# Layer 2 of an eight-core transformer block: query projection and attention context written as six products of 128 columns instead of four of 128 and 256

## The chip, the cores and the metric

The kernel runs on all 8 cores of one Trainium2 chip. Every core runs the same program on data of its own: each of the 4 sequences of 256 tokens is split into two tiles of 128 tokens, and two cores share a sequence, each being responsible for the output of one tile. The time is that of the device in microseconds, from launch to end, of the slowest core; lower is better.

## The reference, cut to what matters

Three layers work on x of shape 4 x 256 x 256: a block of causal attention with a mixture of experts (16 experts and a shared one), then a linear attention with cumulative sums, and then the first block again with the same weights. The change concerns the attention inside the third of these, which this document, like the change, calls the second layer (`L == 1` in the code; the linear attention in between is `gla`).

```python
def _L0_ffn_ref(hidden_states, ln1_w, ln2_w, wq, wk, wv, wo, ...):
    h = rmsnorm(x, ln1_w)
    q = (h @ wq).reshape(b, s, H, HD)        # H = 16 heads of HD = 128
    k = (h @ wk).reshape(b, s, H, HD)
    v = (h @ wv).reshape(b, s, H, HD)
    scores = jnp.einsum('bqhd,bkhd->bhqk', q, k) / np.sqrt(HD)
    scores = jnp.where(causal, scores, -1e9)
    attn = jax.nn.softmax(scores, axis=-1)
    ao = jnp.einsum('bhqk,bkhd->bqhd', attn, v).reshape(b, s, H * HD) @ wo
    x = x + ao
    h = rmsnorm(x, ln2_w)
    ...                                      # gating, experts, shared expert

x = x + 0.5 * _L0_ffn_ref(_layernorm(x), ...)
x = x + _L0_attn_ref(_layernorm(x), ...)
x = x + 0.5 * _L0_ffn_ref(_layernorm(x), ...)
```

## The kernel before, in words

**Three passes for one product.** Every operand is kept as a pair: a high part, rounded to fp32r (`hTh`, `QKh`, `Vh`, `PTh`, `Ch`, `ring_h`), and a low part, the rest (`hTl`, `QKl`, `Vl`, `PTl`, `Cl`, `ring_l`). A product is the sum of three passes on TensorE: low by high, high by high, high by low. Results stand in PSUM (`bank`); ScalarE (ACT) copies a result into the high part, and VectorE (DVE) then subtracts that from the PSUM value to get the low part. `product` issues the three passes as plain matmuls, in an order chosen with `late`, and `rest` is a semaphore that stands ahead of the last pass, which needs the low part that comes late.

**The form that the change touches.** `product_beside` merges two of the passes: a matmul of 128 columns with the low stationary part goes to one PSUM region (`main`), and then one matmul of 256 columns with the high stationary part streams the high and the low moving part side by side, the first half adding to `main` and the second half to a region beside it. What reads the result must add the two regions.

**Two layers, different widths.** In layer 1 (`L == 0`) a core computes queries of both its tiles (256 columns). In layer 2 (`L == 1`) it needs only its own tile, so a head's query is 128 columns, its keys 256 and the context 128.

**The order of the work** is written out by hand for each engine and kept in step by semaphores. The steady step of layer 2's attention, one for each head, is on TensorE: transpose the probabilities of head j-1 (L1156, two matmuls), scores of head j (L1145, three), query and key projection of head j+1 (`project_qk`: four matmuls of lines L1055 and L1061, then six of L1044), context of head j-1 (`context`: four, L1055 and L1061), value projection (`project_v`, six of L1044) and output projection of head j-2 (`project_out`, L1189, three). There are 13 such full steps (j = 2 to 14); before them stand the products of the first heads, after them a last step without a query projection, then the context and output of the last head, and the residual. `keep_warm` issues matmuls of zeros (L1084) at places where TensorE would wait. The low parts on DVE are `qk_low` (L715, L723), `context_low` (L765, L768), `v_low` (L704) and `probsT_low` (L758); the softmax is `masked_scores` (L733) on DVE, the exponential on ACT (L509), and `normalise` (L745, L750) on DVE. Two scores matmuls wait for `qk_ready`, which the last instruction of `qk_low` raises; the second part of `project_out` waits for `ctx_ready`, which `context_low` raises. The step of head 3 also holds `residual` (L682) on DVE.

The weights stream in through SyncE's DMA queue, are rounded by ACT (L480) or POOL (L417), and POOL makes their low parts (L422).

Of the kernel before, what the change touches and what calls it, by code (L numbers as in the profile page):

```python
# [18 lines left out]
F32 = mybir.dt.float32  # L19
# [3 lines left out]
ALU = mybir.AluOpType  # L23
# [4 lines left out]
P = 128  # L28
NB, S, D = 4, 256, 256
TILES, DC = S // P, D // P  # L30
# [125 lines left out]
def program(nc, x_in, att_in, gu_in, dn_in, gate_in, ln_in, ident_in, mask_in, sums_in, out):  # L156
    ctx = ExitStack()
    with ctx:
# [62 lines left out]
        def qk_bank(g): return bank[g % 2]  # L221
# [421 lines left out]
        def _(dve):  # L643
            v = nc.vector
            steps = [0]

            def link(instruction):

                steps[0] += 1
                instruction.then_inc(dve_step, 1)  # L650
                dve.wait_ge(dve_step, steps[0])

            def wrote(instruction):

                steps[0] += 1
                instruction.then_inc(dve_step, 1)
                return steps[0]
# [49 lines left out]
            def attention(L):  # L707
                qn, qkn = len(QUERY_TILES[L]) * P, len(QUERY_TILES[L]) * P + S

                def qk_low(j):  # L710
                    g = H * L + j
                    a = 512 * (g % 2)
                    dve.wait_ge(qk_hi, g + 1)
                    def less(o, n):
                        return v.tensor_tensor(QKl[:, a + o:a + o + n], qk_bank(g)[:, o:o + n],  # L715
                                               QKh[:, a + o:a + o + n].bitcast(F32), ALU.subtract)
                    if L == 0:
                        less(0, qkn).then_inc(qk_ready, 1)
                    else:
                        q_rest = wrote(less(0, P))  # L720
                        less(P, S)
                        dve.wait_ge(dve_step, q_rest)
                        v.tensor_tensor(QKl[:, a:a + P], qk_bank(g)[:, qkn:qkn + P],  # L723
                                        QKl[:, a:a + P].bitcast(F32), ALU.add).then_inc(qk_ready, 1)

                def masked_scores(j):

# [33 lines left out]
                def context_low(j):  # L761
                    g = H * L + j
                    a = S * (g % 2)
                    dve.wait_ge(ctx_hi, g + 1)
                    link(v.tensor_tensor(Cl[:, a:a + qn], ctx_bank[:, 0:qn], Ch[:, a:a + qn].bitcast(F32),  # L765
                                         ALU.subtract))
                    own = Cl[:, a + qn - P:a + qn]
                    v.tensor_tensor(own, bank[6][:, qn:qn + P], own.bitcast(F32), ALU.add).then_inc(ctx_ready, 1)  # L768

                qk_low(0)  # L770
                if L == 0:
# [262 lines left out]
        def _(pe):  # L1034
# [30 lines left out]
            def beside(both, a):  # L1065

                return both[:, :].rearrange("p (k n) -> p k n", k=2)[:, :, a:a + P]

            def hT(c, a, n):
                return hTh[:, S * c + a:S * c + a + n], hTl[:, S * c + a:S * c + a + n]  # L1070

            def part(pair, a, n):
                return pair[0][:, a:a + n], pair[1][:, a:a + n]
# [40 lines left out]
            def attention(L):  # L1114
# [3 lines left out]
                def project_qk(j):  # L1118
                    g = H * L + j
                    rest = wait_hT_high((0, 3)[L], OWN) if j == 0 else None  # L1120
                    w = weights("att", L, "qk", j)
                    after(pe, qk_ready, g - 1)
                    o = qk_bank(g)
                    if L == 0:
                        product(o[:, 0:qn], [(part(w, P * c, P), hT(c, q0, qn)) for c in range(DC)],
                                late=1, rest=rest)
                    else:
                        product_beside(o, 0, qn + S, [(part(w, P * c, P), beside(hT_both, S * c + q0))
                                                      for c in range(DC)], rest=rest)
                    product(o[:, qn:qn + S], [(part(w, D + P * c, P), hT(c, 0, S)) for c in range(DC)])\  # L1130
                        .then_inc(qk_done, 1)

# [27 lines left out]
                def context(j):  # L1160

                    g = H * L + j
                    p = j // 2
                    pe.wait_ge(pt_hi, g + 1)
                    rest = (pt_ready, g + 1)
                    pe.wait_ge(v_ready, v_made_both(L, p))
                    after(pe, ctx_ready, g)
                    def values(t): return part((Vh, Vl), 512 * (p % 2) + 256 * t + HD * (j % 2), HD)
                    def pt(a, n): return part((PTh, PTl), 384 * (g % 2) + a, n)
                    def pt_beside(a): return beside(PT_both, 384 * (g % 2) + a)  # L1170
                    if L == 0:
                        product(ctx_bank[:, 0:S], [(values(0), pt(0, S))], stop=False, late=1, rest=rest)
                        product_beside(bank[6], P, S, [(values(1), pt_beside(S))], start=False)\
                            .then_inc(ctx_done, 1)
                    else:
                        product_beside(bank[6], 0, P, [(values(t), pt_beside(P * t)) for t in range(TILES)],
                                       rest=rest).then_inc(ctx_done, 1)

                def project_out(j):
                    g = H * L + j  # L1180
# [280 lines left out]
```

## Time and profile before

| | |
|---|---|
| median of 3 runs | 282.24 us (280.98 to 282.77) |
| profiled execution, its own time | 282.54 us |
| span of the slowest core (core 1) in it | 280.5 us (the 8 cores: 273.9 to 280.5) |
| TensorE (PE) matmuls, core 1 | busy 261.8 us, 93% |
| weight loads (PEld) | 239.2 us, 85% |
| VectorE (DVE) | 211.1 us, 75% |
| ScalarE (ACT) | 157.2 us, 56% |
| GpSimd (POOL) | 170.9 us, 61% |
| layer 2's attention, first query product to residual | 184.18 to 241.90 us, 57.7 us |

The span is that of the slowest core, from its first to its last instruction; the time of the execution is 2.0 us longer. PE stands for matmuls and PEld for the weight loads ahead of them; both are drawn as overlapping bars, so their busy shares say that there was work, not that the array ran at its peak. All rows below are of core 1.

### The profile page before, as it was taken

The numbers are of one execution on the slowest core, as the hardware profiler recorded it, in microseconds if no ns is written. First come the engines' busy times: TensorE is split into PE (matmuls) and PEld (weight loads), VectorE is DVE, ScalarE is ACT, GpSimd is POOL, SyncE is SP. The second block draws the span as 40 slices with busy tenths as digits, with TensorE's granted clock in tenths as the row PEclk, the third lists the DMA queues.
The fourth block names the chain that finished last, engine by engine and source line by source line (L and its number), as shares of the span: only waits on it lengthen the run. The fifth ranks groups of instructions, "written<-read, shape, count | busy, mean of one in ns | idle before, by whom it ended". The sixth has DMA issues, their size and how long they took to land.

```text
span 280.5 us, 5602 instructions; the slowest of 8 cores (273.9 to 280.5 us)
## 1 busy us (share of the span) xinstructions
PE 261.8 (93%) x1865; PEld 239.2 (85%) x1865; DVE 211.1 (75%) x702; ACT 157.2 (56%) x403; POOL 170.9 (61%) x144
## 2 busy tenths in 40 slices
PE   8599999999998977999999989999999999979995
PEld 2398899999996766999999966588999998669995
DVE  3878888787876799555567988759888888589543
ACT  2339768787773453666545733236666775435451
POOL 0647799999945338697633744021999994146460
PEclk9689999999999979799999999999999999997999
DMA  5634565656663045445532360000445556033200
GB/s 121 199 76 126 148 188 156 187 176 186 179 174 112 2 112 152 147 140 165 150 82 68 114 153 0 2 6 32 120 147 157 171 164 185 4 112 112 58 0 19
DMA packets 16155, 32.29 MB, mean 115 GB/s; under 512 B 2048, under 2 KB 2816, under 8 KB 16128
## 3 DMA queue, kind: packets, MB, share of 16 engines
q1 hardware_dynamic: 15408, 31.53, 39.3%
q10 hardware_dynamic: 720, 0.41, 0.6%
q8 instruction: 15, 0.25, 0.3%
q14 instruction: 12, 0.10, 0.1%
HBM read 31.80 MB, written 0.13 MB: 114 GB/s over the span
## 4 chain that ended last, share of the span: by engine, by line
PE 54%; DVE 30%; ACT 7%; issue 3%; POOL 3%; DMA 2%; SPq 0%; DVEq 0%; ACTq 0%
PE bank L1044 35%; PE bank L1189 4%; ACT bank L509 4%; PE bank L1145 3%; PE bank L1084 3%; DVE QK L715 3%; DVE work L750 3%; PE bank L1255 2%; DVE bank L733 2%; DVE rt L367 2%; DVE work L831 2%; PE bank L1156 2%; DVE Vl L704 2%; DVE Cl L768 2%; PE bank L1061 1%
## 5 line engine op out<-in xcount | busy, mean ns | idle before, releaser
L422 POOL TENSOR_TENSOR ring_l<-raw,ring_h 128x512 fp32r<-128x512 f32 (+1 forms) x82 | 114.8, 1414 | 67.2 <-ACT ring_h L480 65.6
L480 ACT ACTIVATE ring_h<-raw 128x512 fp32r<-128x512 f32 (+1 forms) x67 | 45.0, 690 | 1.4 <-DMA raw<-att_dram 1.4
L1044 PE MATMUL bank<-ring_h,hT 128*128 128x256 f32 (+1 forms) x200 | 36.3, 304 | 0.0
L509 ACT ACTIVATE bank<-bank,nmax 128x256 f32<-128x256 f32 (+1 forms) x48 | 19.7, 410 | 25.2 <-DVE nmax L733 25.2
L824 DVE SCALAR_TENSOR_TENSOR work<-work,bank 128x192 f32<-128x192 f32 (+2 forms) x54 | 15.7, 333 | 23.3 <-ACT work L564 23.2
L422 POOL TENSOR_TENSOR kept_l<-raw,kept_h 128x768 fp32r<-128x768 f32 (+2 forms) x18 | 29.4, 1642 | 3.5 <-ACT kept_h L480 2.8
L1044 PEld LDWEIGHTS bank<-ring_h,hT 128*128 128x128 f32 x200 | 30.8, 192 | 0.0
L1044 PE MATMUL bank<-kept_h,hT 128*128 128x384 f32 (+2 forms) x144 | 29.4, 327 | 0.0
L1044 PE MATMUL bank<-hT,ring_h 128*128 128x256 f32 x192 | 28.9, 288 | 0.0
L1084 PE MATMUL bank<-zeros 128*128 128x512 bf16 x85 | 25.3, 430 | 1.2 <-DVE zeros L954 1.2
L1044 PEld LDWEIGHTS bank<-hT,ring_h 128*128 128x128 f32 x192 | 25.9, 196 | 0.0
L564 ACT ACTIVATE work<-bank,half_rstd 128x384 f32<-128x384 f32 (+2 forms) x27 | 14.8, 554 | 19.2 <-PE bank L1044 12.3
L1145 PE MATMUL bank<-QK 128*128 128x128 f32 (+1 forms) x144 | 25.3, 299 | 0.1
L1044 PEld LDWEIGHTS bank<-kept_h,hT 128*128 128x128 f32 x144 | 24.8, 199 | 0.0
L571 ACT ACTIVATE PT<-bank 128x384 fp32r<-128x384 f32 (+1 forms) x27 | 12.6, 467 | 21.5 <-PE bank L1255 21.4
L715 DVE TENSOR_TENSOR QK<-bank,QK 128x512 fp32r<-128x512 f32 (+2 forms) x48 | 20.8, 460 | 3.4 <-ACT QK L500 3.4
L1044 PE MATMUL bank<-ring_l,hT 128*128 128x256 f32 (+1 forms) x100 | 22.8, 310 | 0.0
L500 ACT ACTIVATE QK<-bank 128x512 fp32r<-128x512 f32 (+1 forms) x32 | 17.4, 544 | 6.1 <-PE bank L1044 6.0
L750 DVE TENSOR_SCALAR work<-bank,rinv 128x256 f32<-128x256 f32 (+1 forms) x48 | 19.6, 437 | 1.4 <-DVE rinv L745 0.3
L1044 PE MATMUL bank<-hT,ring_l 128*128 128x256 f32 x96 | 20.1, 291 | 0.0
L1145 PEld LDWEIGHTS bank<-QK 128*128 128x128 f32 x144 | 19.2, 190 | 0.7 <-DVE QK L723 0.5
L733 DVE CUSTOM_DVE_ANT_0 bank<-bank,mask 128x256 f32<-128x256 f32 (+1 forms) x48 | 17.7, 396 | 2.7 <-PE bank L1145 2.6
(159 smaller groups left out, 630.3 us busy)
## 6 DMA issues: line engine op xcount, KB each, us to landing
raw<-att_dram SPq DMA_DIRECT2D x68, 256.0 KB, 2.8
raw<-gu_dram SPq DMA_DIRECT2D x18, 384.0 KB, 3.4
raw<-dn_dram SPq DMA_DIRECT2D x10, 384.0 KB, 3.5
raw<-gu_dram SPq DMA_DIRECT2D x4, 256.0 KB, 2.9
raw<-gu_dram SPq DMA_DIRECT2D x2, 352.0 KB, 3.9
raw<-dn_dram SPq DMA_DIRECT2D x2, 256.0 KB, 2.8
X<-x_dram SPq DMA_DIRECT2D x2, 128.0 KB, 3.2
mask<-mask_dram ACTq DMA_DIRECT2D x1, 192.0 KB, 6.8
```

The source lines that it names most:

```text
L422: nc.gpsimd.tensor_tensor(lo, raw_place(n), hi.bitcast(F32), ALU.subtract)\
L480: nc.scalar.activation(place(piece)[0], raw_place(n), ACT.Copy).then_inc(act_rounded, 1)
L500: nc.scalar.activation(QKh[:, 512 * (g % 2):512 * (g % 2) + qkn], qk_bank(g)[:, 0:qkn], ACT.Copy).then_inc(qk_hi, 1)
L509: last = nc.scalar.activation(score_bank(g)[:, a:b], score_bank(g)[:, a:b], ACT.Exp, bias=nmax[:, q:q + 1], scale=-1.0, accum_out=rsum[:, ...
L564: nc.scalar.activation(tanh_t[u % 2][:, 0:width(u)], gate_bank(u), ACT.Tanh, scale=half_rstd[:, t:t + 1])\
L715: return v.tensor_tensor(QKl[:, a + o:a + o + n], qk_bank(g)[:, o:o + n], QKh[:, a + o:a + o + n].bitcast(F32), ALU.subtract)
L733: return v.tensor_tensor_reduce(out=score_bank(g)[:, a:b], in0=score_bank(g)[:, a:b], in1=added[:, a:b], scale=-SCALE, scalar=3.0e38, op0= ...
L750: last = v.tensor_scalar(probs[g % 2][:, a:b], score_bank(g)[:, a:b], rinv[:, q:q + 1], None, ALU.mult)
L824: made = [wrote(v.scalar_tensor_tensor(tanh_t[u % 2][:, o], tanh_t[u % 2][:, o], 1.0, gate_bank(u)[:, o], ALU.add, ALU.mult)) for o in halves]
L1044: last = nc.tensor.matmul(o, a, b, start=start and n == 0, stop=stop and n == len(hi + lo) - 1, skip_group_check=not (start and stop))
L1084: nc.tensor.matmul(idle[:, :], zeros[:, 0:P], zeros[:, :], start=True, stop=True)
L1145: last = nc.tensor.matmul(score_bank(g)[:, a:a + keys], part(qk, P * m, P)[q], part(qk, qn, keys)[k], start=n == 0, stop=q == 1, skip_grou ...
```

## The change: what it does

In layer 2 alone, the query projection and the context become plain three-pass products: six matmuls of 128 columns into one PSUM region, where there were two of 128 and two of 256 into two regions. DVE then has nothing to add: the low part of query and keys is one subtraction of 384 columns instead of three instructions, and the low part of the context one instruction instead of two with a wait between them. In both products the semaphore `rest` now stands behind four matmuls, where it stood behind two. Layer 1 runs the same instructions as before.

```diff
                     dve.wait_ge(qk_hi, g + 1)
-                    def less(o, n):
-                        return v.tensor_tensor(QKl[:, a + o:a + o + n], qk_bank(g)[:, o:o + n],
-                                               QKh[:, a + o:a + o + n].bitcast(F32), ALU.subtract)
-                    if L == 0:
-                        less(0, qkn).then_inc(qk_ready, 1)
-                    else:
-                        q_rest = wrote(less(0, P))
-                        less(P, S)
-                        dve.wait_ge(dve_step, q_rest)
-                        v.tensor_tensor(QKl[:, a:a + P], qk_bank(g)[:, qkn:qkn + P],
-                                        QKl[:, a:a + P].bitcast(F32), ALU.add).then_inc(qk_ready, 1)
+                    v.tensor_tensor(QKl[:, a:a + qkn], qk_bank(g)[:, 0:qkn], QKh[:, a:a + qkn].bitcast(F32),
+                                    ALU.subtract).then_inc(qk_ready, 1)
...
-                    link(v.tensor_tensor(Cl[:, a:a + qn], ctx_bank[:, 0:qn], Ch[:, a:a + qn].bitcast(F32),
-                                         ALU.subtract))
-                    own = Cl[:, a + qn - P:a + qn]
-                    v.tensor_tensor(own, bank[6][:, qn:qn + P], own.bitcast(F32), ALU.add).then_inc(ctx_ready, 1)
+                    low = v.tensor_tensor(Cl[:, a:a + qn], ctx_bank[:, 0:qn], Ch[:, a:a + qn].bitcast(F32),
+                                          ALU.subtract)
+                    if L == 0:
+                        link(low)
+                        own = Cl[:, a + qn - P:a + qn]
+                        low = v.tensor_tensor(own, bank[6][:, qn:qn + P], own.bitcast(F32), ALU.add)
+                    low.then_inc(ctx_ready, 1)
...
-                    if L == 0:
-                        product(o[:, 0:qn], [(part(w, P * c, P), hT(c, q0, qn)) for c in range(DC)],
-                                late=1, rest=rest)
-                    else:
-                        product_beside(o, 0, qn + S, [(part(w, P * c, P), beside(hT_both, S * c + q0))
-                                                      for c in range(DC)], rest=rest)
+                    product(o[:, 0:qn], [(part(w, P * c, P), hT(c, q0, qn)) for c in range(DC)],
+                            late=1, rest=rest)
...
-                        product_beside(bank[6], 0, P, [(values(t), pt_beside(P * t)) for t in range(TILES)],
-                                       rest=rest).then_inc(ctx_done, 1)
+                        product(ctx_bank[:, 0:P], [(values(t), pt(P * t, P)) for t in range(TILES)],
+                                late=1, rest=rest).then_inc(ctx_done, 1)
```

The order of instructions on TensorE in one full step of layer 2's attention, before; the names are out<-moving, stationary, then the shape of the result and the number of matmuls:

```order
L1156 MATMUL bank4<-ident,work 128x128 x2
L1145 MATMUL bank3<-QK 128x256 x3
L1055 MATMUL bank0<-hT,ring_l 128x128 x2
L1061 MATMUL bank0<-hT,ring_h 128x2x128 x2
L1044 MATMUL bank0<-hT,ring_h 128x256 x4
L1044 MATMUL bank0<-hT,ring_l 128x256 x2
L1055 MATMUL bank6<-PT,Vl 128x128 x2
L1061 MATMUL bank6<-PT,Vh 128x256 x2
```

The same stretch after the change, where the lines have other numbers (L1038 is the plain `product`):

```order
L1146 MATMUL bank4<-ident,work 128x128 x2
L1135 MATMUL bank3<-QK 128x256 x3
L1038 MATMUL bank0<-hT,ring_l 128x128 x2
L1038 MATMUL bank0<-hT,ring_h 128x128 x4
L1038 MATMUL bank0<-hT,ring_h 128x256 x4
L1038 MATMUL bank0<-hT,ring_l 128x256 x2
L1038 MATMUL bank6<-PT,Vl 128x128 x2
L1038 MATMUL bank6<-PT,Vh 128x128 x4
```

Nothing has moved in order; in the query and in the context product two matmuls of 256 columns have become four of 128, so that the step holds 32 matmuls where it held 28.

On DVE the rows of one full step before, from the normalised probabilities to the next mask:

```order
L750 TENSOR_SCALAR work<-bank3,rinv 128x256 [waits probsT_done,dve_step]
L715 TENSOR_TENSOR QK<-bank0,QK 128x128 [waits qk_hi]
L715 TENSOR_TENSOR QK<-bank0,QK 128x256
L723 TENSOR_TENSOR QK<-bank0,QK 128x128 [waits dve_step]
L765 TENSOR_TENSOR Cl<-bank6,Ch 128x128 [waits ctx_hi]
L768 TENSOR_TENSOR Cl<-bank6,Cl 128x128 [waits dve_step]
L704 TENSOR_TENSOR Vl<-bank5,Vh 128x256 [waits v_hi]
L733 ISA bank2,nmax<-bank2,mask 128x256 [waits scores_done]
```

And after:

```order
L741 TENSOR_SCALAR work<-bank3,rinv 128x256 [waits probsT_done,dve_step]
L714 TENSOR_TENSOR QK<-bank0,QK 128x384 [waits qk_hi]
L756 TENSOR_TENSOR Cl<-bank6,Ch 128x128 [waits ctx_hi]
L704 TENSOR_TENSOR Vl<-bank5,Vh 128x256 [waits v_hi]
L724 ISA bank2,nmax<-bank2,mask 128x256 [waits scores_done]
```

Three instructions and both waits of DVE for itself (`dve_step`) behind the subtractions are gone; the rest stands in the same order.

## Rows read from the trace of the kernel before

**Rows 1.** The page: its first line, and the granted TensorE clock in 40 slices.

```profile
span 280.5 us, 5602 instructions; the slowest of 8 cores (273.9 to 280.5 us)
...
PEclk9689999999999979799999999999999999997999
```

**Rows 2.** Windows: layer 2's attention in five pieces (busy us and instructions, clock, DMA).

```profile
184.18:190.27 6.09, 5.89 (x45) 5.27 (x44) 4.10 (x16) 2.66 (x8) 1.90 (x2) 1.00 0.17 41
190.27:191.98 1.71, 1.22 (x6) 0.84 (x7) 1.65 (x6) 0.77 (x2) 0.00 (x0) 1.00 0.02 6
191.98:235.79 43.81, 43.61 (x366) 43.12 (x365) 37.89 (x145) 30.86 (x90) 36.78 (x35) 1.00 0.49 142
235.79:238.59 2.80, 2.49 (x16) 1.65 (x15) 2.37 (x10) 1.46 (x5) 0.00 (x0) 1.00 0.48 144
238.59:241.90 3.31, 3.20 (x17) 2.16 (x18) 1.44 (x5) 0.66 (x2) 0.00 (x0) 1.00 0.03 7
```

**Rows 3.** Timeline of PE, one full step (start, us, engine, line, out<-in).

```profile
216.01 0.38 PE L1156 MATMUL bank<-ident,work 128*128 128x128 f32 x2
...
216.59 0.34 PE L1055 MATMUL bank<-hT,ring_l 128*128 128x128 f32 x2
216.76 0.45 PE L1061 MATMUL bank<-hT,ring_h 128*128 128x256 f32 x2
217.05 0.64 PE L1044 MATMUL bank<-hT,ring_h 128*128 128x256 f32 x4
...
217.77 0.34 PE L1055 MATMUL bank<-PT,Vl 128*128 128x128 f32 x2
...
219.32 0.27 PE L1156 MATMUL bank<-ident,work 128*128 128x128 f32 x1
```

**Rows 4.** Timeline of PEld, the weight loads of the same step.

```profile
215.91 0.24 PEld L1156 LDWEIGHTS bank<-ident,work 128*128 128x128 f32 x2
216.12 0.42 PEld L1145 LDWEIGHTS bank<-QK 128*128 128x128 f32 x3
216.47 0.31 PEld L1055 LDWEIGHTS bank<-hT,ring_l 128*128 128x128 f32 x2
216.71 0.30 PEld L1061 LDWEIGHTS bank<-hT,ring_h 128*128 128x128 f32 x2
216.94 0.55 PEld L1044 LDWEIGHTS bank<-hT,ring_h 128*128 128x128 f32 x4
```

**Rows 5.** Timeline of PEld behind the attention: the gating product, matmuls of 16 columns.

```profile
245.78 0.53 PEld L1044 LDWEIGHTS bank<-gwh,hT 128*128 128x128 f32 x4
246.23 0.30 PEld L1044 LDWEIGHTS bank<-kept_l,hT 128*128 128x128 f32 x2
```

**Rows 6.** Groups of DVE in layer 2's attention (count, busy us, mean ns, idle before).

```profile
L715 DVE TENSOR_TENSOR QK<-bank,QK 128x256 fp32r<-128x256 f32 x16 | 6.6, 415 | 0.0
...
L768 DVE TENSOR_TENSOR Cl<-bank,Cl 128x128 fp32r<-128x128 f32 x16 | 4.7, 292 | 0.6
L715 DVE TENSOR_TENSOR QK<-bank,QK 128x128 fp32r<-128x128 f32 x16 | 4.5, 283 | 1.7 <-ACT QK L500 1.7
...
L723 DVE TENSOR_TENSOR QK<-bank,QK 128x128 fp32r<-128x128 f32 x16 | 4.5, 281 | 0.0
L745 DVE RECIPROCAL rinv<-rsum 128x1 f32<-128x1 f32 x16 | 2.6, 163 | 5.0 <-ACT bank L509 5.0
...
L682 DVE TENSOR_SCALAR Y<-X,mv,scales 128x256 f32<-128x256 f32 x1 | 0.6, 593 | 0.0
```

**Rows 7.** Timeline: TensorE's waits at the start and the end.

```profile
187.38 0.30 PEld L1145 LDWEIGHTS bank<-QK 128*128 128x128 f32 x2 [0.34 <-DVE QK L723]
...
238.59 0.20 PEld L1156 LDWEIGHTS bank<-ident,work 128*128 128x128 f32 x2 [0.58 <-DVE work L750]
...
239.96 0.30 PEld L1061 LDWEIGHTS bank<-PT,Vh 128*128 128x128 f32 x2 [0.16 <-DVE PT L758]
...
241.13 0.29 DVE L768 TENSOR_TENSOR Cl<-bank,Cl 128x128 fp32r<-128x128 f32 x1
```

## The prediction

> **What bounds the kernel now.** I read the windows first: the stretch that the change touches runs from 184.18 to 241.90 us on the slowest core, and most of it is the 13 full steps, 43.81 us, in which TensorE's matmuls are busy for 43.61 us and the granted clock is 1.00 [rows 2]. Busy bars overlap, so this alone doesn't say that TensorE has no room. The spacing does. In the timeline of one step the transposes start at 216.01 and those of the next step at 219.32, 3.31 us [rows 3]. Six matmuls of 256 columns follow each other from 217.05 to 217.77, 0.12 us each [rows 3]. The step has 18 of those (three scores, six key, six value, three output): 2.16 us. The query product of two and two takes from 216.47 to 216.94 in the weight loads and from 216.59 to 217.05 in the matmuls, 0.46 to 0.47 us [rows 3, 4], and the context product is the same form: 0.93 us for both. The two transposes take 215.91 to 216.12, 0.21 us [rows 4]. The sum is 3.30 us, all of the step. TensorE is full, back to back, and has nothing in which more work could hide.
>
> DVE is nearly as tight. It is the engine that the chain of waits runs through here, since it too comes round once in 3.3 us, but its only regular idle time is the wait for ACT's exponential, 5.0 us over the 16 heads, some 0.3 a step [rows 6]. So the two engines run in lockstep: 13 steps of 3.30 us would be 42.9 us and the windows show 43.81, so about 0.9 us is stall. Its source is DVE: in the step of head 3 it also makes the residual's input, 0.59 us (L682) [rows 6], and since it has no slack it needs the next steps to catch up, in which TensorE waits for `qk_ready`.
>
> **Part 1, matmuls: two of 256 columns become four of 128, twice a step.** The columns streamed are the same, 768 a product. What decides is how closely matmuls of 128 columns can follow each other when each brings its own weights. In the query product of before four loads take 0.47 us; if the two that stand under 256 columns take 0.12 each, the two of 128 columns take 0.11 each [rows 3, 4]. Two other places say that this is the weight load's own pace and not the stream's: the transposes, also 128 columns, are 0.105 apart [rows 4], and the gating product's matmuls of only 16 columns follow each other at (246.23 - 245.78) / 4 = 0.11 [rows 5]. Eight times fewer columns buy nothing, so the floor is the load. Six matmuls then cost 6 x 0.11 = 0.66 where four cost 0.46: +0.20 us for a product, +0.40 for a step, and a step becomes 3.70 us. For the 13 full steps that is 26 products, +5.3 us. The bounds: 0.105 (the transposes) gives 0.63, +0.17 a product against 0.46, +4.4 us; 0.12 (the pace under 256 columns) gives 0.72, +0.26, +6.8 us. I take 0.11, the value that two of the rows give. That six matmuls now add to the same 128 columns in a row costs nothing extra, as the gating product adds six times to the same 16 columns at 0.11.
>
> **Part 2, DVE.** Query and keys: subtractions of 128 columns (283 ns) and 256 (415 ns) and an addition of 128 (281 ns) become one subtraction of 384. From 128 to 256 columns adds 132 ns, so 384 take about 0.55 us: 0.43 us less. Context: the addition (292 ns) goes with the wait ahead of it [rows 6]. DVE has then some 0.6 to 0.7 us less to do in a step in which TensorE needs 0.4 more, so it has about a microsecond of slack and is out of the bound. What is late next is TensorE itself. The gain in the full steps is only the stall: the residual's 0.59 us disappears in the slack, and 0.9 us come back. ACT and POOL have the same instructions as before in longer steps; POOL is busy for 36.78 of 43.81 us [rows 2], so it isn't the next bound.
>
> **Part 3, the ends, where TensorE waits and DVE is on the path.** In the first two pieces (7.80 us [rows 2]) the scores of head 0 wait 0.34 us for the addition of L723 [rows 7]. Removing it brings `qk_ready` about 0.28 us forward; the query product of head 1 costs +0.20 there, but mostly inside that wait. The query product and the context of head 0 also cost nothing on the path: the merged form waits for a low part behind two matmuls, as the last context does for 0.16 us [rows 7], and now four matmuls stand ahead of that wait. The query product of head 2 stands ahead of a wait for the first probabilities, which these 0.20 us only fill. If the cover of these four products were gone it would cost 0.8 us. I take -0.3 us for these pieces, with bounds of -0.5 and +0.3. In the last step TensorE waits 0.58 us for the probabilities [rows 7]; the context's +0.20 lies inside that, and DVE gets to the last mask sooner by about an addition, 0.29 us less its overlap: -0.2. The last piece is a pure chain: the context product loses the 0.16 us wait and gains 0.20 of matmuls of which the first four fill it, -0.15; the addition of L768 (292 ns and the gap for its wait, 0.32) is gone, -0.3: together -0.45 [rows 7].
>
> **The sum.** +5.3 - 0.9 - 0.3 - 0.2 - 0.45 = +3.4 us. Nothing ahead of 184.18 changes, and what follows 241.90 starts from the same event with the same queues, so it is only moved. The profiled execution, 282.54 us with a span of 280.5 [rows 1], becomes some 286.0; it is 0.3 above the median, so for the median I forecast 282.24 + 3.4 = **285.6 us**. With the bounds of part 1 and 3 the theory spans +2.3 (0.105, everything else as taken) to +5.5 (0.12 and nothing gained at the start): 284.5 to 287.7. If the 0.9 us of stall also stayed, 0.11 gives 286.5.
>
> **Rivals.**
> *The short matmuls overlap better in a row of six.* In the timeline of single matmuls the pair of L1055 and the first of L1061 start within 216.59 and 216.76, 0.085 apart on average, less than the 0.11 of their loads; only the two of 256 columns behind them (to 217.05) make the group slow, 0.145 each [rows 3]. If 0.085 were the pace of a longer row, a product would be 0.51 us, +0.05, 26 products +1.3, less the gains of 1.85: -0.6, 281.7 us. Against it: the weight loads, which come first, don't show 0.085 anywhere, and the 16-column row has six in a row at 0.11 [rows 5]. The Trainium skill has a figure that speaks for this side ("TensorE: Matmul & The Clock Gate", section "Back-to-back issue gap": a stream of load and matmul pairs at 128 columns runs at about 81 ns each). By that a product would be 0.49 us, the step 0.06 longer, and the kernel about 1 us faster than now; the trace's 0.11 disagrees with it.
>
> *The load is hidden entirely, and the kernel gets faster.* This decides from the point where six matmuls take less than 0.46 + 0.07 = 0.53 us, since the gains outside are 1.85 us over 26 products. The price at the other end is a stream bound of about 0.06 us for 128 columns, half of the 0.12 for 256: 0.36 us, -0.10 a product, -2.6 and -1.85, 277.8 us, with DVE then close to the bound again. No row shows two consecutive loads closer than 0.105.
>
> *The clock falls.* The same columns would be spread over a longer time. In all the pieces here the granted clock is 1.00 and stays there even in the last piece, half of which is waits [rows 2]; elsewhere the page shows slices at 0.6 to 0.9 [rows 1]. Time spent at the lower of its two levels (1.2 GHz instead of 2.4) inside the full steps would cost about half of itself; six microseconds of it would add 3 us: 288.6.
>
> *DVE is what bounds, and the matmuls are hidden*: then the step would shrink by DVE's 0.6 us. The sum of 3.30 us of matmuls in a step of 3.30 excludes it.
>
> **How the numbers follow.** The load's pace with all the terms as taken (284.5 to 287.7): 0.72. The same with the stall not given back (286.5): 0.08. Partial overlap (281.7): 0.08. Full overlap (277.8): 0.05. Clock (288.6): 0.07. The range of 8 in 10 leaves out the two overlaps and most of the clock: 283.3 to 287.8. A measurement of this kernel can tell about 1%, 2.8 us, from no change. Slower by more: about 0.8 of the first case, all of the second and of the clock, 0.73. Faster by more: the full overlap, 0.05. The rest, 0.22, is within 1%.
>
> **What the profile after would show.** Right: transposes 3.70 us apart in the full steps, the six loads of a query product over 0.66 us, no TensorE wait for the query's low part in the full steps, including the one with the residual; DVE idle for about a microsecond a step, and now waiting for scores from TensorE; 47.9 to 48.2 us for the 13 steps where 43.81 were; the last piece near 2.9 us instead of 3.31. Wrong in part 1: steps other than 3.70 with TensorE still back to back. Wrong in part 2: TensorE waiting for DVE. What would overturn the forecast is a row of six loads closer than 0.09 us.

## The result and the profile after

| | before | after |
|---|---|---|
| first timing, median | 282.5 us (4 runs) | 285.77 us (4 runs) |
| ratio | | 1.0147, 95% interval 1.0076 to 1.0219 |
| timed again later, in more rounds | 283.05 us (17 runs) | 284.98 us (6 runs) |
| ratio | | 1.0113, 95% interval 1.0067 to 1.0160 |
| profiled execution, slowest core | 280.5 us (core 1) | 284.2 us (core 2) |

The changed kernel is slower, by some 1.1 to 1.5%. The forecast was 285.6 us, +3.4. Executions of before in which the cores of one die ran slower (up to 301 us) are in its medians and not in the ratios.

The page of the changed kernel, its first line and the granted clock; they answer to [rows 1]:

```profile
span 284.2 us, 5678 instructions; the slowest of 8 cores (280.8 to 284.2 us)
...
PEclk9999999999999997899999999999999999999999
```

The windows of the same five pieces, on core 2 (stretch, length, then busy us of PE, PEld, DVE, ACT and POOL, clock, DMA); they answer to [rows 2]:

```profile
184.12:190.16 6.04, 6.04 (x52) 5.80 (x50) 3.58 (x12) 2.66 (x8) 1.91 (x2) 1.00 0.12 43
190.16:191.79 1.63, 1.16 (x10) 0.92 (x9) 1.57 (x5) 0.77 (x2) 0.00 (x0) 1.00 0.00 1
191.79:240.00 48.21, 48.21 (x418) 48.21 (x418) 34.43 (x106) 32.52 (x90) 36.65 (x35) 1.00 0.50 134
240.00:242.64 2.64, 2.34 (x17) 1.78 (x16) 1.90 (x7) 1.46 (x5) 0.00 (x0) 1.00 0.15 58
242.64:245.57 2.93, 2.93 (x19) 2.21 (x20) 0.86 (x3) 0.66 (x2) 0.00 (x0) 1.00 0.00 0
```

Three things stand in these rows. The 13 full steps went from 43.81 to 48.21 us and TensorE is now busy in all of them. The four pieces around them got shorter. DVE is busy for 34.43 us of the longer stretch where it was for 37.89 of the shorter: idle for 1.06 us a step instead of 0.46. The granted clock stayed at 1.00, the higher level. Since core 2 reached this stretch as core 1 had in the run before (184.12 against 184.18), and the rest is equal (from 245.57 to the end of the span 38.6 us, before 38.6), the two spans differ by this stretch alone: 3.7 us.

The timeline of PE's weight loads in one full step after the change; it answers to [rows 4]:

```profile
217.66 0.24 PEld L1146 LDWEIGHTS bank<-ident,work 128*128 128x128 f32 x2
217.87 0.42 PEld L1135 LDWEIGHTS bank<-QK 128*128 128x128 f32 x3
218.22 0.31 PEld L1038 LDWEIGHTS bank<-hT,ring_l 128*128 128x128 f32 x2
218.45 0.99 PEld L1038 LDWEIGHTS bank<-hT,ring_h 128*128 128x128 f32 x8
219.37 0.31 PEld L1038 LDWEIGHTS bank<-hT,ring_l 128*128 128x128 f32 x2
219.61 0.31 PEld L1038 LDWEIGHTS bank<-PT,Vl 128*128 128x128 f32 x2
219.84 0.53 PEld L1038 LDWEIGHTS bank<-PT,Vh 128*128 128x128 f32 x4
220.29 0.30 PEld L1038 LDWEIGHTS bank<-ring_l,hT 128*128 128x128 f32 x2
...
221.37 0.25 PEld L1146 LDWEIGHTS bank<-ident,work 128*128 128x128 f32 x2
```

The context's six loads take from 219.61 to 220.29, 0.68 us or 0.113 each. The query's two and eight loads hold four of 256 columns (keys): 218.22 to 219.37 is 1.15 us, less 4 x 0.12, leaves 0.67 for six. Transposes stand 3.71 us apart (217.66 to 221.37). The forecast had 0.66 and 3.70.

DVE's groups in the same stretch after the change (count, busy us, mean ns, idle time before and what ended it); they answer to [rows 6]:

```profile
L714 DVE TENSOR_TENSOR QK<-bank,QK 128x384 fp32r<-128x384 f32 x16 | 8.9, 557 | 3.4 <-ACT QK L500 2.1
...
L704 DVE TENSOR_TENSOR Vl<-bank,Vh 128x256 fp32r<-128x256 f32 x15 | 6.4, 424 | 6.5 <-ACT Vh L492 6.3
...
L682 DVE TENSOR_SCALAR Y<-X,mv,scales 128x256 f32<-128x256 f32 x1 | 0.8, 783 | 0.0
```

The subtraction of 384 columns takes 557 ns (0.55 was forecast). The new idle time stands ahead of the value's low part, 6.5 us in all, ended by ACT's high part: what DVE now waits for in the steps is ACT's copy of the values, not the scores.

The last piece after the change, the weight loads of PE; it answers to [rows 7]:

```profile
242.64 0.20 PEld L1146 LDWEIGHTS bank<-ident,work 128*128 128x128 f32 x2 [0.64 <-DVE work L741]
...
243.55 0.30 PEld L1038 LDWEIGHTS bank<-PT,Vl 128*128 128x128 f32 x2 [0.18 <-ACT PT L518]
243.77 0.54 PEld L1038 LDWEIGHTS bank<-PT,Vh 128*128 128x128 f32 x4
...
244.99 0.19 PEld L1179 LDWEIGHTS bank<-ring_h,Ch 128*128 128x128 f32 x1
245.15 0.19 PEld L1179 LDWEIGHTS bank<-ring_h,Cl 128*128 128x128 f32 x1
```

The wait of 0.16 us for the probabilities' low part in the middle of the context product is gone, and so is the wait for the second addition ahead of the last output matmul.

### The profile page after: what moved, and what is told of

The parts are those of the page before. It is cut to its first block, busy times and chain, and to the rows that moved or that the text cites. A ratio compares the mean times of both kernels' runs of the same rounds, so it can differ in the third digit from the quotient of the medians.

```text
span 284.2 us, 5678 instructions; the slowest of 8 cores (280.8 to 284.2 us)
## 1 busy us (share of the span) xinstructions
PE 264.0 (93%) x1925; PEld 241.7 (85%) x1929; DVE 205.1 (72%) x654; ACT 159.0 (56%) x403; POOL 170.6 (60%) x144
## 4 chain that ended last, share of the span: by engine, by line
PE 56%; DVE 18%; POOL 10%; DMA 6%; ACT 6%; issue 3%; DVEq 0%; ACTq 0%
PE bank L1038 38%; POOL ring_l L422 5%; PE bank L1078 5%; DMA raw<-att_dram 4%; PE bank L1135 3%; PE bank L1179 3%; POOL kept_l L422 3%; PE bank L1245 2%; DVE rt L367 2%; DVE work L825 2%; PE bank L1146 2%; DVE ry L373 2%; DMA raw<-dn_dram 2%; ACT bank L509 1%; DVE cw L864 1%
## 5 line engine op out<-in xcount | busy, mean ns | idle before, releaser
L1038 PE MATMUL bank<-ring_h,hT 128*128 128x256 f32 (+1 forms) x200 | 36.8, 307 | 0.0
L1038 PE MATMUL bank<-hT,ring_h 128*128 128x256 f32 (+1 forms) x256 | 36.1, 284 | 0.0
L1038 PEld LDWEIGHTS bank<-hT,ring_h 128*128 128x128 f32 x256 | 32.2, 191 | 0.0
L1038 PEld LDWEIGHTS bank<-ring_h,hT 128*128 128x128 f32 x200 | 31.3, 194 | 0.0
L1038 PE MATMUL bank<-kept_h,hT 128*128 128x384 f32 (+2 forms) x144 | 28.0, 316 | 0.0
L1038 PE MATMUL bank<-hT,ring_l 128*128 128x256 f32 (+1 forms) x128 | 24.9, 277 | 1.0 <-POOL ring_l L422 1.0
L1078 PE MATMUL bank<-zeros 128*128 128x512 bf16 x81 | 23.9, 424 | 1.4 <-DVE zeros L948 1.2
L1038 PE MATMUL bank<-ring_l,hT 128*128 128x256 f32 (+1 forms) x100 | 23.7, 319 | 0.2 <-POOL ring_l L422 0.2
L1038 PEld LDWEIGHTS bank<-kept_h,hT 128*128 128x128 f32 x144 | 23.4, 189 | 0.0
L714 DVE TENSOR_TENSOR QK<-bank,QK 128x512 fp32r<-128x512 f32 (+1 forms) x32 | 19.8, 619 | 3.4 <-ACT QK L500 2.1
L1038 PEld LDWEIGHTS bank<-hT,ring_l 128*128 128x128 f32 x128 | 19.8, 190 | 1.7 <-ACT hT L469 1.2
L1245 PE MATMUL bank<-ident,work 128*128 128x128 f32 x75 | 13.2, 282 | 8.2 <-DVE work L825 4.7
L724 DVE CUSTOM_DVE_ANT_0 bank<-bank,mask 128x256 f32<-128x256 f32 (+1 forms) x48 | 17.8, 398 | 4.0 <-PE bank L1135 2.7
```

Source lines behind the costliest of these rows:

```text
L714: v.tensor_tensor(QKl[:, a:a + qkn], qk_bank(g)[:, 0:qkn], QKh[:, a:a + qkn].bitcast(F32), ALU.subtract).then_inc(qk_ready, 1)
L724: return v.tensor_tensor_reduce(out=score_bank(g)[:, a:b], in0=score_bank(g)[:, a:b], in1=added[:, a:b], scale=-SCALE, scalar=3.0e38, op0= ...
L1038: last = nc.tensor.matmul(o, a, b, start=start and n == 0, stop=stop and n == len(hi + lo) - 1, skip_group_check=not (start and stop))
L1078: nc.tensor.matmul(idle[:, :], zeros[:, 0:P], zeros[:, :], start=True, stop=True)
L1245: last = nc.tensor.transpose(turned[:, P * n:P * n + P], hid_t[u % 2][:, a:a + P], ident[:, :])
```

## The experiments

The pieces are read on the slowest core of each kernel's profile. The first is counted from the last transpose of the norm to the first transposes of probabilities (183.10 to 190.27 before), the second to the next transposes; then follow the 13 full steps, the last step and the last piece. The eight cores of a run agree within 0.2 us in the sum, in the mixed kernel within 0.3, as said below. Single executions of one kernel differ by more than a percent (the kernel before took from 280.0 to 283.7 us in the later rounds), so where a run below has one execution its time is given for the record, and the argument rests on the pieces.

| us | first | second | 13 steps | last step | last piece | sum |
|---|---|---|---|---|---|---|
| before | 7.17 | 1.71 | 43.81 | 2.80 | 3.31 | 58.8 |
| after | 7.12 | 1.63 | 48.21 | 2.64 | 2.93 | 62.5 |
| query only | 7.12 | 1.70 | 45.57 | 2.64 | 3.31 | 60.3 |
| query of 64 columns | 7.12 | 1.64 | 48.20 | 2.64 | 2.92 | 62.5 |
| DVE kept | 7.38 | 1.63 | 48.51 | 2.64 | 3.25 | 63.4 |
| no additions | 6.92 | 1.71 | 43.08 | 2.64 | 2.99 | 57.3 |
| residual early | 7.17 | 1.71 | 43.16 | 2.79 | 3.31 | 58.1 |
| keys in halves | 8.75 | 1.69 | 50.99 | 2.64 | 3.32 | 67.4 |
| mixed, queries 0 to 2 | 7.11 | 1.64 | 42.83 | 2.66 | 2.93 | 57.2 |
| mixed, query 0 | 7.16 | 1.65 | 43.08 | 2.66 | 2.93 | 57.5 |

**1. One of the two products alone.** The context of the kernel before is put back into the changed one:

```diff
-                        product(ctx_bank[:, 0:P], [(values(t), pt(P * t, P)) for t in range(TILES)],
-                                late=1, rest=rest).then_inc(ctx_done, 1)
+                        product_beside(bank[6], 0, P, [(values(t), pt_beside(P * t)) for t in range(TILES)],
+                                       rest=rest).then_inc(ctx_done, 1)
```

> Only the query projection of layer 2 is in the plain form of six matmuls of 128 columns (with one subtraction of 384 columns on DVE); the context keeps its two and two matmuls and its addition. If a short matmul costs 0.11 us because of its weight load and TensorE is the only bound, the full step is half way between 3.30 and 3.70: 3.50 us, 45.5 us for the 13 steps. If DVE still bounds something (it has lost 0.4 us of its 0.6), some steps are longer than 3.50, above all the one with the residual. If the extra time came from the context product (fresh probabilities, waits) and not from the number of short matmuls, the step is near 3.3.

One execution took 283.06 us (before, on the same chip: 283.64). Its windows, the 13 steps:

```profile
191.08:236.65 45.57, 45.56 (x392) 45.42 (x391) 37.55 (x120) 31.52 (x90) 36.79 (x35) 1.00 0.48 140
```

The steps are 3.49 to 3.50 us, but the residual's is 3.72 (3.70 to 3.71 on the other cores, whose 13 steps take 45.7 us). So half the short matmuls bring half the price, as the load theory says. In the step of the residual TensorE still loses 0.22 us, in the context product, ahead of the matmuls that need the low part of the probabilities: two loads that are 0.23 us elsewhere take 0.45.

```profile
199.91 0.31 PEld L1046 LDWEIGHTS bank<-PT,Vl 128*128 128x128 f32 x2
200.36 0.30 PEld L1052 LDWEIGHTS bank<-PT,Vh 128*128 128x128 f32 x2
```

**2. Load or stream.** In the changed kernel the query product streams 64 of its 128 columns; the queries of the other 64 tokens are left out, so its output is not the layer's:

```diff
-                    product(o[:, 0:qn], [(part(w, P * c, P), hT(c, q0, qn)) for c in range(DC)],
+                    n = qn if L == 0 else qn // 2
+                    product(o[:, 0:n], [(part(w, P * c, P), hT(c, q0, n)) for c in range(DC)],
                             late=1, rest=rest)
```

> The changed kernel, but the query products of layer 2 stream only the first 64 of their 128 columns; the queries of the other half of the tokens are left out. If the weight load sets the pace of a short matmul, nothing changes: step 3.70 us, 48.2 us for the 13 steps, query loads still 0.11 apart. If the stream sets it (time in proportion to the columns), the six query matmuls fall from 0.66 to about 0.33 us and the step to 3.37 us. If half of it is overlap, the step is between, about 3.5 us.

One execution took 285.34 us. The windows of the 13 steps and the loads of a step:

```profile
191.04:239.24 48.20, 48.20 (x418) 48.20 (x418) 34.42 (x106) 32.54 (x90) 36.62 (x35) 1.00 0.45 135
```

```profile
217.46 0.31 PEld L1038 LDWEIGHTS bank<-hT,ring_l 128*128 128x128 f32 x2
217.69 0.99 PEld L1038 LDWEIGHTS bank<-hT,ring_h 128*128 128x128 f32 x8
218.61 0.30 PEld L1038 LDWEIGHTS bank<-hT,ring_l 128*128 128x128 f32 x2
```

Half the columns change nothing, not by 0.01 us a step: 217.46 to 218.61 is the same 1.15 us. The price of a short matmul doesn't depend on its columns. All matmuls here bring a full load of 128 x 128 weights, so that the price is the load's, and not some other fixed cost of a pair of load and matmul, fits all rows but was not tested by itself: no run varied the weights.

**3. The same price elsewhere.** In the kernel before, the key product is issued as two products of 128 columns:

```diff
-                    product(o[:, qn:qn + S], [(part(w, D + P * c, P), hT(c, 0, S)) for c in range(DC)])\
-                        .then_inc(qk_done, 1)
+                    halves = range(0, S, P) if L else (0,)
+                    n = P if L else S
+                    for a in halves:
+                        last = product(o[:, qn + a:qn + a + n],
+                                       [(part(w, D + P * c, P), hT(c, a, n)) for c in range(DC)])
+                    last.then_inc(qk_done, 1)
```

> The kernel before, but each key product of layer 2 is issued as two products of 128 columns, twelve short matmuls instead of six of 256 columns; nothing else changes. If a short matmul costs a load of 0.11 us whatever it stands beside, the key product goes from 0.72 to 1.32 to 1.34 us: a step of 3.30 becomes 3.90, and the 13 steps 50.5 to 51 us (12 of them, since the last full step has a key product too: all 13). If the price seen in the changed kernel came from accumulating into one region or from the query and context products alone, the step is nearer to 3.3.

One execution took 290.77 us. The loads of a key product, and the windows of the 13 steps:

```profile
214.10 0.53 PEld L1044 LDWEIGHTS bank<-hT,ring_h 128*128 128x128 f32 x4
214.55 0.30 PEld L1044 LDWEIGHTS bank<-hT,ring_l 128*128 128x128 f32 x2
214.78 0.53 PEld L1044 LDWEIGHTS bank<-hT,ring_h 128*128 128x128 f32 x4
215.22 0.30 PEld L1044 LDWEIGHTS bank<-hT,ring_l 128*128 128x128 f32 x2
215.45 0.30 PEld L1055 LDWEIGHTS bank<-PT,Vl 128*128 128x128 f32 x2
```

```profile
193.44:244.43 50.99, 50.99 (x444) 50.87 (x443) 39.84 (x146) 32.06 (x90) 36.56 (x35) 1.00 0.46 129
```

Twelve loads take 1.35 us, 0.1125 each, in two PSUM regions and with the key weights: the price belongs to the number of matmuls, whatever they add to. The steps are 3.90 to 3.91 us but for the first (4.11).

**4. DVE's work put back.** The changed kernel's matmuls, with as many instructions on DVE as before:

```diff
-                    v.tensor_tensor(QKl[:, a:a + qkn], qk_bank(g)[:, 0:qkn], QKh[:, a:a + qkn].bitcast(F32),
-                                    ALU.subtract).then_inc(qk_ready, 1)
...
+                        q_rest = wrote(less(0, P))
+                        less(P, S)
+                        dve.wait_ge(dve_step, q_rest)
+                        less(0, P).then_inc(qk_ready, 1)
```

> The matmuls of the changed kernel, but DVE issues as many instructions in layer 2 as before: query and keys in three with its own wait, context in two with its own wait; the last of each repeats the subtraction of its 128 columns instead of adding a second region. If TensorE alone bounds the full steps of the changed kernel, they stay at 3.70 us (48.2 us for 13, the step with the residual included, since DVE then needs 3.30 of 3.70 and catches up 0.40 a step), and only the ends get longer: about 0.3 us in the last piece and 0.1 to 0.2 before the first transposes. If dropping DVE's work was what kept the result down to +3.3 us inside the steps, then 0.6 us a step comes back and they are longer than 3.70, 3.9 or more.

One execution took 287.83 us. Eleven of the steps stay at 3.70 to 3.71 us. Two don't: the first is 3.97, and the one behind the residual's is 3.76; the residual's own is 3.71. The loads where the first step stalls:

```profile
193.12 0.19 PEld L1147 LDWEIGHTS bank<-QK 128*128 128x128 f32 x1
193.48 0.30 PEld L1147 LDWEIGHTS bank<-QK 128*128 128x128 f32 x2 [0.17 <-DVE QK L715]
```

So in the steps DVE's relief is worth 0.3 us here, not nothing: in the first step the scores of head 2 wait for DVE's third instruction on its query. Elsewhere in the steps it is worth nothing but the 0.06 us behind the residual's; before the first transposes it is worth 0.26, and in the last piece 0.32.

**5. DVE's work taken away.** The kernel before without its two additions. The part high by low of the query and of the context is computed and left out of the result; DVE runs the instructions of the changed kernel.

> The matmuls of the kernel before, but DVE drops both additions of layer 2 as the changed kernel does; the second region (high stationary by low moving part) is computed and left out of the result. It shows what DVE's part is worth with 28 matmuls a step. If TensorE's 3.30 us is a bound of its own, equal to DVE's by coincidence, the 13 steps take 42.7 to 42.9 us instead of 43.81 (only the stall goes), the last step 2.6 instead of 2.80 and the last piece 3.0 instead of 3.31: -1.6 us in all. If DVE was the bound and the matmuls only filled the time, the step falls by DVE's 0.6 us, to 2.7 to 2.9 us, and the 13 steps to 37 us.

One execution took 280.15 us. The windows of the 13 steps, and the loads in the step with the residual:

```profile
190.89:233.97 43.08, 42.87 (x366) 42.73 (x365) 33.27 (x106) 31.50 (x90) 36.81 (x35) 1.00 0.51 145
```

```profile
199.10 0.31 PEld L1049 LDWEIGHTS bank<-PT,Vl 128*128 128x128 f32 x2
199.76 0.30 PEld L1055 LDWEIGHTS bank<-PT,Vh 128*128 128x128 f32 x2 [0.35 <-DVE PT L749]
```

Steps stay at 3.28 to 3.30 us with DVE idle for a good 0.7 us in each: the matmuls' 3.30 is a bound of its own. (The other seven cores have 43.21 to 43.28 us for the 13 steps.) The expectation missed one thing: the residual's step still takes 3.70. The loads say why: the context product waits 0.35 us for the probabilities' low part, which stands behind the residual on DVE. The kernel before has the same wait of 0.34 us in its profile, in that step:

```profile
200.41 0.31 PEld L1055 LDWEIGHTS bank<-PT,Vl 128*128 128x128 f32 x2
201.07 0.30 PEld L1061 LDWEIGHTS bank<-PT,Vh 128*128 128x128 f32 x2 [0.34 <-DVE PT L758]
```

In the changed kernel four matmuls stand ahead of this wait, the query product ahead of it is longer too, and the loads go through from 201.07; the longer query product alone leaves 0.22 us of the wait (experiment 1):

```profile
201.07 0.31 PEld L1038 LDWEIGHTS bank<-PT,Vl 128*128 128x128 f32 x2
201.31 0.53 PEld L1038 LDWEIGHTS bank<-PT,Vh 128*128 128x128 f32 x4
201.75 0.19 PEld L1038 LDWEIGHTS bank<-ring_l,hT 128*128 128x128 f32 x1
```

**6. The residual's instruction moved, in the kernel before.**

```diff
+                if L:
+                    residual(OWN)
                 qk_low(0)
...
-                    if j in (2, 3) and j - 2 in QUERY_TILES[L]:
+                    if L == 0 and j in (2, 3):
                         residual(j - 2)
```

> The kernel before with one instruction moved: DVE makes the residual's input of layer 2 ahead of the first low part, where it waits 1.3 us for ACT anyway, instead of in the step of head 3. If the stall of 0.9 us in the 13 steps comes from this instruction, which DVE has no slack to absorb, they take 43.0 to 43.1 us instead of 43.81 (the first step's 3.49 us has another cause, the addition for head 2, and stays), and everything else as before. The rival: the long steps have another cause (value products, weights), and the 13 steps stay at 43.8 us.

One execution took 278.95 us. The 13 steps take 43.16 us: 0.65 of the 0.9 us of stall came from this one instruction. The first step's 3.50 stays, as expected. The fifth step takes 3.43 us instead of 3.30. In the kernel before that step, 3.51 us, holds the same delay, and the trace shows where it starts:

```profile
204.66 0.16 DVE L745 RECIPROCAL rinv<-rsum 128x1 f32<-128x1 f32 x1 [0.35 <-ACT bank L509]
205.10 0.48 DVE L750 TENSOR_SCALAR work<-bank,rinv 128x256 f32<-128x256 f32 x1 [0.27 <-DVE rinv L745]
...
206.36 0.30 PEld L1145 LDWEIGHTS bank<-QK 128*128 128x128 f32 x2 [0.17 <-DVE QK L723]
```

DVE's second instruction starts 0.44 us behind the first, where it is 0.20 in every other step; the query's low part is late by that, and the scores wait for it. It is so on all eight cores of the four kernels in which DVE has equally many instructions ahead of this one (before, and experiments 3, 4 and 6: the 513th on DVE that the profile shows), and in none of the others, whose DVE order has another instruction at that place. What holds DVE there is open.

**7 and 8. Each form where it costs least.** The merged form with its additions in the full steps, the plain one where TensorE waits, and the residual early (the cut shows TensorE's part; the eighth run has `PLAIN_Q = (0,)`):

```diff
+PLAIN_Q, PLAIN_CTX = (0, 1, 2), (0, H - 1)
...
-                    if L == 0:
+                    if L == 0 or j in PLAIN_Q:
                         product(o[:, 0:qn], [(part(w, P * c, P), hT(c, q0, qn)) for c in range(DC)],
...
+                    if L and j in PLAIN_CTX:
+                        product(ctx_bank[:, 0:P], [(values(t), pt(P * t, P)) for t in range(TILES)],
+                                late=1, rest=rest).then_inc(ctx_done, 1)
```

> The plain form only where TensorE has waits: the queries of heads 0, 1 and 2 and the contexts of heads 0 and 15; the merged form with its additions in all full steps; and the residual's input made early. Expected: up to the first transposes about the same 7.1 us as in the changed kernel, or a little less; the first full step 3.3 instead of 3.49 (no addition for head 2), the 13 steps 42.9 us, the last piece 2.93. In all 57.4 to 57.7 us from the last transpose of the norm to the residual, against 58.8 before and 62.5 after. The rival: DVE, which has its additions again, stalls TensorE somewhere else, and the 13 steps stay at 43.5 or more.

> As the mixed kernel before it in this call, but of the queries only that of head 0 is plain. The two query products of heads 1 and 2 save 0.20 us of TensorE each on the path ahead of the first transposes (7.0 us or less), while the addition for head 2 is back and makes the first full step 3.49. Sum 57.4 to 57.7 us, about 1.2 us less than before; the median 281.1 where the kernel before has 282.4, a ratio of 0.996 whose interval may well hold 1. If DVE's additions for heads 1 and 2 cost more than their matmuls save, it is slower than the other mixed kernel.

One execution of the first took 281.43 us; the 13 steps on core 2:

```profile
192.41:235.24 42.83, 42.83 (x366) 42.83 (x366) 37.02 (x143) 31.85 (x90) 36.80 (x35) 1.00 0.50 147
```

That is 13 times 3.295, no stall at all, though DVE has its additions back. Its sum is 57.2 us (57.45 on one core, of which the last section speaks). Against the kernel before that is 1.64 us less (58.81 to 57.17): 0.67 are the residual's (58.14 in experiment 6), 0.97 the two forms'. The second was timed: 280.63 us against 282.0, ratio 0.9949, interval 0.9913 to 0.9986. Its first step takes 3.56 us where 3.49 was expected, and its first piece 7.16 instead of 7.0 or less. In both TensorE waits for an addition: the scores of head 1 for 0.23 us and those of head 2 for 0.17, each behind L724. So what the two query products save the additions take back. By the traces plain queries for heads 0 to 2 are the better choice by 0.3 us.

**9 and 10. Both timed again.**

> The mixed kernel with the plain queries of heads 0 to 2, timed. Its stretch from the last transpose of the norm to the residual was 57.15 to 57.45 us on the cores of its one look, against 58.8 before: 1.4 to 1.6 us less, so a ratio of 0.995 to 0.994. If it is not below 1, what the trace shows in this stretch is lost elsewhere.

> The changed kernel again, timed in more rounds. The stretch is 3.75 us longer on every core, and nothing behind it differs, so the ratio should be 1.0133 (3.75 of 282.2). If it is nearer to 1.005 or to 1.02, what stands ahead of the stretch differs too between the two programs.

The mixed kernel: 280.51 us against 283.05, ratio 0.9918, interval 0.9875 to 0.9960, so faster than the kernel before by 0.4 to 1.3%; the trace's 1.6 us (0.994) lies inside. The changed kernel: ratio 1.0113, interval 1.0067 to 1.0160, with 1.0133 inside. All eight cores of its second profile have the same sum as in the first, 62.5 us.

One more form wasn't tried: merged matmuls of 256 columns that write both halves to the same 128 columns of PSUM. It would save the additions without more matmuls, but each element would be written twice within one instruction, and no run here shows what that leaves.

## Why the prediction came out as it did, by its own steps

**TensorE full in the steps: right.** No additions leaves them at 3.28 to 3.30, and every short matmul added lengthens them (3.50, 3.71, 3.91).

**Part 1, 0.11 us for a short matmul, 3.70 us a step: right.** 0.113 was measured; a product costs +0.205 us ((3.705 - 3.295) / 2). The forecast's 26 x 0.20 is 5.2 and not 5.3 us; 26 x 0.205 is 5.3. Half the columns changed nothing (experiment 2), the same pace came with other weights and regions (3), and half the products cost half (1). Both overlap rivals fall with this. That the price belongs to each matmul and not to its columns is shown; that it is the load's own, as the forecast says, is the reading that fits, and untested. The Trainium skill's 81 ns for a pair of load and matmul at 128 columns ("TensorE: Matmul & The Clock Gate", "Back-to-back issue gap") isn't what this kernel's fp32r operands show. The Trainium skill, "TensorE: Matmul & The Clock Gate", section "LDWEIGHTS (loading the stationary operand)", puts a load at its columns divided by 1.2, an estimate of 107 ns for 128 columns; by that rule the floor is the load's, and the measured 0.113 is close to it.

**Part 2: the 0.9 us of stall came back, as forecast, but the account of it was half wrong.** The forecast laid all of it to the residual's instruction, and to TensorE waiting for `qk_ready` in the steps behind it. The steps of before show three sources. First, 0.2 us stand in the first step, ahead of the residual: 3.50 us before, 3.29 without additions, so it is the addition for head 2. Second, the residual's 0.65 (6). The largest part of it, 0.4, is in the residual's own step (3.71), where TensorE waits for `pt_ready` and not for `qk_ready`; relief of DVE doesn't remove it: in experiment 5 the step is 3.71 us, though DVE has so little to do that it waits 0.29 us for ACT's copy of the values. The values' low part, the residual (0.84 us there), the mask and the probabilities' low part then follow one another. Two more matmuls ahead of the wait and a longer query product do remove it, 0.2 us each. The rest of the 0.65 is in the fourth and fifth steps (3.41 and 3.51), which do wait for the query's low part as the forecast said. Third, 0.13 us of the fifth step are DVE's late start there, which stays when the residual is moved. So DVE's slack, in which the forecast let the residual disappear, is not what covered the wait in its own step. Also wrong: DVE's new idle time isn't ended by the scores but by ACT's high part of the values, 6.3 us.

**Part 3, the ends.** The last step gave -0.16 (forecast -0.2) and the last piece -0.38 (-0.45). The first two pieces gave -0.13 where -0.3 was forecast. This is the term that was mis-sized: the additions were worth -0.25 (7.17 to 6.92 in experiment 5), but of the three query products one wasn't covered (6.92 to 7.12, +0.20). It is head 1's: the scores of head 0 no longer wait after the change, and those of head 1 do instead:

```profile
188.43 0.30 PEld L1135 LDWEIGHTS bank<-QK 128*128 128x128 f32 x2 [0.18 <-DVE QK L714]
```

The forecast had this product mostly inside the wait of head 0. The context of head 0 gave -0.08.

**The sum.** 13 steps +4.40 (forecast +5.3 - 0.9 = +4.4), ends -0.13, -0.16 and -0.38: +3.7 us in the trace against +3.4. The median moved by +3.3 in the first timing and +1.9 in the second, with 3.75 (1.0133) inside both intervals. So the first median's 285.8 against the forecast's 285.6 is closer than either can be known; the terms are checked by the trace, where the start was too good by 0.2 us and the last piece by 0.1. The bounds of the range, +2.3 and +5.5, don't follow from the terms named for them: with -0.3 for the start the lower one is +2.55, and with nothing gained there the upper one is +5.25; the numbers given use the bounds of the start, -0.5 and +0.3.

**The clock** stayed at its higher level in all pieces of every kernel here, also where 32 or 34 matmuls stood in a step. The rival didn't occur. The forecast called half of the last piece waits; the matmuls of zeros of `keep_warm` fill most of them, so that TensorE is busy for 3.20 of its 3.31 us [rows 2].

## What to carry to other kernels

Before splitting or merging matmuls count them, not their columns: when each brings new weights, one of 16, 64 or 128 columns costs the same here, and one of 256 only a little more (0.113 against 0.12 us), so on a full TensorE a vector addition elsewhere is cheaper than two more matmuls. Use the form with more matmuls where TensorE waits anyway (at the start and the end of the stretch), and place a semaphore behind as many independent matmuls as there are. A single instruction on an engine that is only just not the bound can cost more than its own length: look for the step that is longer than its neighbours, and at which wait in it.

## What was not expected of the hardware

`residual`'s subtraction and scaling on DVE (L682, 128 x 256, SBUF to SBUF) took 593 ns before and 783 ns after, at the same place in the order, and 404 ns where it was moved ahead. The traces show what goes with it, before, after and in experiment 6:

```profile
198.77 1.29 POOL L422 TENSOR_TENSOR ring_l<-raw,ring_h 128x512 fp32r<-128x512 f32 x1
199.62 0.59 DVE L682 TENSOR_SCALAR Y<-X,mv,scales 128x256 f32<-128x256 f32 x1
...
199.18 1.28 POOL L422 TENSOR_TENSOR ring_l<-raw,ring_h 128x512 fp32r<-128x512 f32 x1 [0.45 <-ACT ring_h L480]
199.83 0.78 DVE L682 TENSOR_SCALAR Y<-X,mv,scales 128x256 f32<-128x256 f32 x1
...
182.23 0.40 DVE L682 TENSOR_SCALAR Y<-X,mv,scales 128x256 f32<-128x256 f32 x1
```

In both kernels DVE's instruction ends 0.15 us behind the POOL instruction that was running when it started (200.06 and 200.21; 200.46 and 200.61), and it takes 0.40 us where POOL runs nothing. It is so on all eight cores of every profile: with 0.68 us of POOL's instruction left it takes 0.83 us. So this instruction costs DVE whatever POOL has left to do, and its 0.59 us in the forecast was an accident of time. That it waits for POOL is the plain reading; no run moved POOL's work to test it.

The last step takes 2.64 to 2.71 us in the mixed kernel, but 2.79 on one core of each of its two profiles. Both are cores on which ACT once had to wait for a weight tile to arrive by DMA (0.40 and 0.29 us), and DVE then for ACT's copy of the values; the other cores don't show these waits. In the kernel before, whose DVE is late from the fifth step on, it is 2.76 to 2.81 on all cores. DVE has no slack in the merged steps to make up for a delay, so it still has it in the last step.
